# A sparse graph-attention layer: the plan for early edges split over two stages, and tile 30 searched in stage one

### What is the reference?

```python
h0  = jnp.maximum(layernorm(x), 0.0)                    # x: 6144 x 512
h   = jnp.einsum('ni,hif->hnf', h0, W)
s1  = jnp.einsum('hnf,hf->hn', h, a1)
s2  = jnp.einsum('hnf,hf->hn', h, a2)
scores = leaky_relu(s1[:, :, None] + s2[:, None, :], 0.2)
scores = jnp.where(adj[None] > 0, scores, -9e15)
att = softmax(scores, axis=-1)
out = x + elu(heads_side_by_side(jnp.einsum('hnm,hmf->hnf', att, h)))
```

### What was edited?

The plan is no longer a stage. Its part that needs only the found edges is made on VectorE at the end of stage one, and the two products over the lists follow the last projection on TensorE. Its part that needs all projected tiles (bounds, mean row) stands at the head of the edge stage: look-ups wait for the bounds, all gathers for the stored mean row. The searches of tiles 0 to 29 are spread over 45 rounds, not 48; tile 30 is packed in round 45 and searched after, and two more adjacency halves (63 and 64, tiles 31 and 32) are loaded before stage one ends. The edge stage searches tiles 31 to 47.

```diff
 def project_and_scan(...)
-    HB = 3
+    HB, SCANNED = 3, TILES - 3
-    dve_round = spread_over([c for _, _, c in dve_items], TILES)
+    dve_round = spread_over([c for _, _, c in dve_items], SCANNED)
-    act_items = [(t, half) for t in range(EARLY) for half in range(2)]
-    act_round = [max(0, rounds_of[t][0] - 1) for t, half in act_items]
+    act_items = [(t, half) for t in range(EARLY + 1) for half in range(2)]
+    act_round = [max(0, rounds_of[t][0] - 1) for t, half in act_items[:-2]] + [SCANNED, SCANNED]
...
+            for i in range(2 * EARLY + 3, 2 * EARLY + 5):      # sync, after the last round
+                load_adj(sp, sb, adj, i)
...
+            def count_early():                                 # vector
+                dve.wait_ge(sb["cut_step"], cut_count(EARLY))
+                dve.wait_ge(sb["checked"], 2 * EARLY)
...
+                (used, in_rows, degree, in_slots, listed, falling, empty, half, half_sq,
+                 flags, row numbers, column: the plan's operations on found edges)
+            def place_early():
+                dve.wait_ge(lists_placed, 1)
...
+                (neg_centre, list starts and flags from psP)
             rank_last(nc, dve, sb, EARLY - 1)
+            count_early()
+            for n in range(2 * len(segments_of(EARLY))):
+                scan_step(nc, dve, sb, EARLY, n, EARLY)
+            place_early()
...
             for t in range(TILES):                             # tensor
                 turn(t + 1)
                 project(t)
+            pe.wait_ge(degrees_ready, 1)
+            pe.wait_ge(made, 2)
+            nc.tensor.matmul(psP[:, 0], sb["earlier"][:], listed[:], start=True, stop=True)
+            nc.tensor.matmul(psP[:, 1], sb["ones"][:], listed[:], start=True, stop=True).then_inc(lists_placed, 1)

-def plan(nc, sb, table):
...

 def attend_edges(...)
-    dve_items = [(t, n) for t in range(EARLY, TILES) for n in range(2 * len(segments_of(t)))]
+    dve_items = [(t, n) for t in range(EARLY + 1, TILES) for n in range(2 * len(segments_of(t)))]
...
+            nc.gpsimd.memset(mean_row[:, 1, 0:HF], 0.0).then_inc(dummy_set, 1)
+            nc.gpsimd.memset(mean_row[:, 1, HF:TABLE], NEG_BIG).then_inc(dummy_set, 1)
+            pool.wait_ge(mean_stored, 16)                      # gpsimd, before the first gather
...
+            sp.wait_ge(dummy_set, 2)
+            sp.wait_ge(mean_ready, 2)
+            sp.dma_start(table[N:N + 2].rearrange("(o r) d -> o r d", o=1), mean_row).then_inc(mean_stored, 16)
             load_x(0)
...
+            def set_bounds():                                  # vector
+                nc.vector.tensor_reduce(most[:, 0:H], S2(sb)..., AX.X, ALU.max).then_inc(most_ready, 1)
+                nc.vector.tensor_reduce(most[:, H:2 * H], S2(sb)..., AX.X, ALU.min).then_inc(most_ready, 1)
+                own(0)
+                dve.wait_ge(most_turned, 1)
...
+                (hi_lo, ext; mean_row from nodes_summed; bound8, raw, spread, bound, flags)
+                for kind, p0, p1, t0, nt in (("A", 0, 8, 0, 1), ("B", 0, 2, 1, 1), ("B", 2, 12, 2, 10), ("C", 0, 36, 12, 36)):
+                    for src, o in ((S1(sb), 2), (sb["bound"], 2 + H)):
...
+                        nc.vector.tensor_copy(sb["info" + kind][:, p0:p1, s:s + H], part).then_inc(bounds_set, 1)
-            own(0)
+            set_bounds()
             own(1)
             front(0)
...
             def look_up(u):                                    # tensor
...
+                pe.wait_ge(bounds_set, 8)
...
+            pe.wait_ge(most_ready, 2)
+            nc.tensor.transpose(psO[0:H, 1, 0, 0:P], most[:, 0:H], sb["ident"][:])
+            nc.tensor.transpose(psO[0:H, 1, 0, P:2 * P], most[:, H:2 * H], sb["ident"][:]).then_inc(most_turned, 1)
+            nc.tensor.matmul(psO[:, 1, 1], sb["ones"][:], sb["node_sum"][:], start=True, stop=True).then_inc(nodes_summed, 1)
+            pe.wait_ge(extremes_ready, 2)
+            nc.tensor.matmul(psD[:, 1, 0:2 * H], sb["ones"][0:H, :], ext[:], start=True, stop=True).then_inc(extremes_spread, 1)
             look_up(0)
```

More of the change, by code:

```diff
@@ L422, in project_and_scan @@
     scanned_in = {t: r[-1] for t, r in rounds_of.items()}
-    act_items = [(t, half) for t in range(EARLY) for half in range(2)]
-    act_round = [max(0, rounds_of[t][0] - 1) for t, half in act_items]
+    act_items = [(t, half) for t in range(EARLY + 1) for half in range(2)]
+    act_round = [max(0, rounds_of[t][0] - 1) for t, half in act_items[:-2]] + [SCANNED, SCANNED]
+    E = next(k for k, v in enumerate(VISITS) if v.tile >= EARLY)
+    kinds = (("A", 0, 8), ("B", 8, 20), ("C", 20, E))
     assert all(act_round[2 * t] >= scanned_in[t - 2] for t in range(2, EARLY))
@@ L442, in project_and_scan @@
         found = buf("found", [P, 2, SLOTS["A"]])
+        degree, half, listed, empty = (buf(n, [P, E]) for n in ("degree", "half", "listed", "empty"))
+        falling = buf("falling_col", [P, E, DIRECT])
+        in_slots, in_rows = buf("in_slots", [P, EARLY]), buf("in_rows", [P, EARLY])
         psT, psH, psS = psum("psT", [P, 2, KC, P]), psum("psH", [P, 2, HF]), psum("psS", [P, 2, 512])
+        psP = psum("psP", [P, 2, E])
+        filled, made, plan_step, degrees_ready, lists_placed = (sem(n) for n in ("filled", "made", "plan_step", "degrees_ready", "lists_placed"))
         stored = [sem(f"stored{u}") for u in range(HB)]
@@ L521, in crowded, with did, settle @@
                                         -float(STEP), 0.0, ALU.add, ALU.max).then_inc(crowd_done, 1)
+            steps = [0]
+            def did(ins):
+                steps[0] += 1
+                ins.then_inc(plan_step, 1)
+            def settle():
+                dve.wait_ge(plan_step, steps[0])
+            def count_early():
+                flags, at = sb["flags"], 0
+                dve.wait_ge(sb["cut_step"], cut_count(EARLY))
+                dve.wait_ge(crowd_done, len(shares))
+                dve.wait_ge(segments_done, len(searches))
+                dve.wait_ge(sb["checked"], 2 * EARLY)
+                dve.wait_ge(filled, 2)
+                dve.wait_ge(made, 2)
+                used = {}
+                for kind, v0, v1 in kinds:
+                    size = (v1 - v0) * SLOTS[kind]
+                    used[kind], at = keys[:, at:at + size].rearrange("p (v s) -> p v s", s=SLOTS[kind]), at + size
+                    did(nc.vector.tensor_scalar(used[kind], sb["info" + kind][:, 0:v1 - v0, 0:SLOTS[kind]], 0.0, None, ALU.is_gt))
+                did(nc.vector.tensor_reduce(in_rows[:], sb["sums"][:, 0:EARLY], AX.X, ALU.add))
+                settle()
+                for kind, v0, v1 in kinds:
+                    did(nc.vector.tensor_reduce(degree[:, v0:v1], used[kind], AX.X, ALU.add))
+                did(nc.vector.tensor_scalar(in_rows[:], in_rows[:], -64.0 * N, None, ALU.add))
+                settle()
+                did(nc.vector.tensor_tensor(listed[:], degree[:], sb["taken"][:, 0:E], ALU.subtract))
+                did(nc.vector.tensor_reduce(in_slots[:, 0:1], degree[:, 0:8], AX.X, ALU.add))
+                did(nc.vector.tensor_reduce(in_slots[:, 1:2], degree[:, 8:10], AX.X, ALU.add))
+                did(nc.vector.tensor_copy(in_slots[:, 2:EARLY], degree[:, 10:E]))
+                settle()
+                nc.vector.tensor_scalar(listed[:], listed[:], 0.0, None, ALU.max).then_inc(degrees_ready, 1)
+                for v0, v1 in runs(0, E, lambda v: (v.kind, v.direct)):
+                    w = VISITS[v0]
+                    did(nc.vector.tensor_scalar(falling[:, v0:v1, 0:w.direct], sb["info" + w.kind][:, w.place:w.place + v1 - v0, 0:w.direct],
+                                                -1.0, float(N + 1), ALU.mult, ALU.add))
+                did(nc.vector.tensor_scalar(empty[:, 0:1], in_slots[:, 0:1], 0.0, None, ALU.is_equal))
+                did(nc.vector.tensor_scalar(empty[:, 8:9], in_slots[:, 1:2], 0.0, None, ALU.is_equal))
+                did(nc.vector.tensor_scalar(empty[:, 10:E], in_slots[:, 2:EARLY], 0.0, None, ALU.is_equal))
+                dve.wait_ge(degrees_ready, 1)
+                did(nc.vector.tensor_scalar(half[:], listed[:], 0.5, None, ALU.mult))
+                settle()
+                did(nc.vector.tensor_tensor(falling[:, :, 0:1], falling[:, :, 0:1], empty[:].unsqueeze(2), ALU.subtract))
+                did(nc.vector.tensor_tensor(sb["half_sq"][:, 0:E], half[:], half[:], ALU.mult))
+                did(nc.vector.scalar_tensor_tensor(flags[:, 0:EARLY], in_slots[:], 17.0, in_rows[:], ALU.mult, ALU.not_equal))
+                for kind, c in (("A", 8), ("B", 12), ("C", COUNT["C"])):
+                    s = SLOTS[kind]
+                    did(nc.vector.tensor_copy(sb["info" + kind][:, :, s + 1:s + 2], sb["row_no"][:].unsqueeze(2).to_broadcast([P, c, 1])))
+                settle()
+                did(nc.vector.tensor_scalar(sb["column"][:, 0:E], falling[:], float(N + 1), None, ALU.min))
@@ new lines, in place_early @@
+            def place_early():
```

(130 more changed lines are left out.)

### Where does the old version spend its time?

How to read it: one execution, slowest core, us unless ns; L and a number is a source line. 1 busy time by engine, 2 the same in 40 slices (tenths; PEclk the granted TensorE clock), 3 DMA queues, 4 the chain that set the end, 5 groups by cost and what they waited for, 6 DMA issues and landing times.

```text
span 815.1 us, 9242 instructions
## 1 busy us (share of the span) xinstructions
PE 612.9 (75%) x2182; PEld 358.2 (44%) x2182; DVE 687.9 (84%) x2066; ACT 471.3 (58%) x695; POOL 389.5 (48%) x775
## 2 busy tenths in 40 slices
PE   0389788997887887553986697767877759998873
PEld 0255445554444444242553354444444435554442
DVE  4659988999776777564999799999999988999995
ACT  0777788799889899224665454647454213233322
POOL 4544443544332332227777336437375655757610
PEclk9989999999887889755799798786888779999997
DMA  9999988999999999218999999999996766969852
GB/s 275 424 378 353 380 335 321 355 386 420 412 376 415 424 418 423 105 56 311 398 411 415 407 364 397 415 414 389 414 400 204 260 198 212 288 212 299 286 173 103
DMA packets 65130, 269.51 MB, mean 331 GB/s; under 512 B 12145, under 2 KB 12145, under 8 KB 52786
## 3 DMA queue, kind: packets, MB, share of 16 engines
q1 hardware_dynamic: 45314, 203.12, 63.6%
q0 software_dynamic: 19760, 65.78, 23.5%
HBM read 243.49 MB, written 25.37 MB: 330 GB/s over the span
## 4 chain that ended last, share of the span: by engine, by line
DVE 35%; issue 7%; PE 7%; DMA 4%; POOL 1%; ACT 0%; DVEq 0%; POOLq 0%
DVE nodes L1101 11%; DMA nodes<-table,list_column 4%; DVE places L248 4%; PE psO L1240 4%; DVE best L237 3%; DVE agg L1112 3%; PE psO L1246 2%; DVE result L1124 2%; DVE to_row L1071 2%; DVE owner L1035 1%; DVE kept L1117 1%; POOL nodes L937 1%; DVE score L1085 1%; DVE infoC L269 1%; DVE chosen L1051 1%
## 5 line engine op out<-in xcount | busy, mean ns | idle before, releaser
L604 PE MATMUL psH<-sb_W,normedT 128*128 128x512 f32 x384 | 230.0, 691 | 0.0
L1240 PE MATMUL psO<-nodes,ident 128*128 128x512 f32 x276 | 181.8, 751 | 44.5 <-issue 41.2
L227 ACT ACTIVATE packed<-adj_rows,eight 128x3072 uint8<-128x3072 int32 x66 | 188.6, 2858 | 0.8
L932 POOL DMA_INDIRECT nodes<-table,column x138 | 135.8, 984 | 84.7 <-PE psD L1247 43.9
L937 POOL DMA_INDIRECT nodes<-table,list_column x109 | 113.1, 1038 | 86.8 <-DVE list_column L1060 54.2
L1101 DVE TENSOR_TENSOR nodes<-nodes,psW 128x2048 f32<-128x2048 f32 (+4 forms) x66 | 138.6, 2140 | 0.0
L646 POOL TENSOR_TENSOR sb_node_sum<-sb_node_sum,h_rows 128x512 f32<-128x512 f32 x48 | 61.2, 1276 | 155.9 <-ACT h_rows L569 155.9
L1246 PE MATMUL psO<-nodes,to_row 128*128 128x512 f32 x218 | 124.6, 660 | 5.7 <-DVE nodes L1101 5.7
L605 PEld LDWEIGHTS psS<-sb_Wa,normedT 128*128 128x128 f32 x384 | 80.0, 208 | 106.2 <-issue 106.2
L248 DVE FIND_INDEX8 places<-best,packed 128x8 uint32<-128x96 f32 (+6 forms) x240 | 109.8, 465 | 0.0
L237 DVE MAX8 best<-packed 128x8 f32<-128x96 f32 (+6 forms) x240 | 102.7, 459 | 6.4 <-ACT packed L227 6.4
(11 more groups left out here) (177 smaller groups left out, 926.4 us busy)
## 6 DMA issues: line engine op xcount, KB each, us to landing
adj_rows<-in_adj_dram SPq DMA_DIRECT2D x66, 1536.0 KB, 10.4
sb_adj_rows<-in_adj_dram SPq DMA_DIRECT2D x30, 1536.0 KB, 11.1
table<-h_rows SPq DMA_DIRECT2D x48, 260.0 KB, 6.6
sb_x_rows<-in_x_dram SPq DMA_DIRECT2D x48, 256.0 KB, 6.8
kept<-in_x_dram SPq DMA_DIRECT2D x19, 512.0 KB, 7.4
out_dram<-result SPq DMA_DIRECT2D x19, 512.0 KB, 4.0
kept<-in_x_dram SPq DMA_DIRECT2D x10, 256.0 KB, 8.7
out_dram<-result SPq DMA_DIRECT2D x10, 256.0 KB, 7.5
```

What stands on the lines that cost most here:

```text
L227: nc.scalar.activation(words.bitcast(mybir.dt.uint8), sb["adj_rows"][buffer_of(i)][:], ACT.Square, bias=sb["eight"][:], scale=-17.0, accum ...
L604: nc.tensor.matmul(psH[:, t % 2], normedT[:, t % 2, kc], sb["W"][:, kc], start=(kc == 0), stop=(kc == KC - 1))
L932: nc.gpsimd.indirect_dma_start(out=nodes[:, node_at[u] + i * w.direct + j], out_offset=None, in_=table, in_offset=bass.IndirectOffsetOnAxi ...
L1240: nc.tensor.matmul(psO[:, o, to], sb["ident"][:], nodes[:, n0 + q, 0:HF], start=a, stop=False)
```

### What were the times without the change?

| what | value |
|---|---|
| median of 3 runs | 816.31 us (811.47 to 816.85) |
| profiled execution's own time | 816.69 us |
| its span | 815.1 us, 9242 instructions |
| VectorE (DVE) busy | 687.9 us (84%) |
| TensorE (PE) busy | 612.9 us (75%) |
| ScalarE (ACT) busy | 471.3 us (58%) |
| GpSimd (POOL) busy | 389.5 us (48%) |
| DMA | 269.51 MB, mean 331 GB/s |

### What happened to the run time?

The kernel now needs 3.0% more time.

The changed kernel takes 835.22 us (median of 10 runs, 832.42 to 835.84); the kernel before, on the same chips, 809.9 us (median of 10, 806.78 to 816.85). The ratio is 1.0295, 95% interval 1.0263 to 1.0327: 3% slower. The profiled execution took 833.18 us, its span is 831.3 us. The traced execution of the kernel before is one of its longer ones (816.69 us), so the spans differ by 16.2 us where the medians differ by 25.3.

The account below looks back on a forecast made before the run. It saw full transfer queues in stage one, busy VectorE and full transfers in the edge stage, and a gap between. Gains of 1 us (gap), 7.7 us (edge-stage transfers) and a little from stage one made 10 us: 806 us, range 798 to 814.

Parts of the forecast that it names:

- The edge stage: Stage after the gap: 3.1 MB fewer transfers at 409 GB/s save 7.7 us, and tile 30's searches leave VectorE.
- The term of 7.7 us: Edge stage: 3.1 MB less to transfer at 409 GB/s, counted as 7.7 us of gain.
- The gap: Between stage one and edge stage: 14.9 us vanish as a stage; first list gather at 363 against 364.25 us, about 1 won.
- The 7.4 us: End of stage one: tile 30's two halves, 3.1 MB at 424 GB/s, delay the last projection by at most 7.4 us.
- The way to the other side that was named: Stage one grows by over 7.4 us, edge stage keeps its length on VectorE's weighting: 818 us; no separate chance given.

### Why was the prediction wrong?

It forecast 806 us, 798 to 814, and faster by over 1% at 0.60. The kernel takes 835.22 us, 3% slower. The 806 us were 10 us less than 816.31, the median of three runs of the kernel before; over ten runs that median is 809.9 us.

**The edge stage (failed).** The prediction took tile 30 away from the edge stage and booked its 7.7 us of transfers as gain, as though the rest of the stage stayed as it was. It did not look at what the shorter list does to the schedule: 17 tiles, spread by cost over the same 18 rounds, make a tile's last searches fall into the next round. ScalarE has two buffers of packed words, so the pack of tile t waits until tile t - 2 has been searched. That wait now ends at the end of VectorE's own round. ScalarE's program has the next unit's weights behind these packs, so they come late, and VectorE waits for them: a cycle between two engines of which before only one waited. From 380 to 640 us ScalarE's idle time before packs went from none that the profile lists to 104.6 us, VectorE's wait for weights from none to 22.6 us, and eight rounds in the middle of the stage took 136.0 us in place of 116.5.

This is the main cause of the measured outcome, and it is shown both ways. With the searches of the changed kernel spread over 17 rounds, and nothing else altered, it took 809.15 us against 835.22. With only the spread of the kernel before altered, to 19 rounds, it took 836.67 against 810.83: the ratio 1.0295 of the full change. That the mechanism is the wait on the buffer rests on the rule in the code and on the traces, where 28 of the 29 packs that waited (in the changed kernel, and in the kernel before with 19 rounds) started 0.08 to 0.09 us after the last search ended; a third buffer of words, which would take the wait away with the same spread, was not tried.

**The term of 7.7 us (open).** The forecast's main gain was 7.7 us in the edge stage, from the 3.1 MB that it no longer loads. With 17 rounds the traced stretch from the first weighting to the end is 425.2 us (804.3 - 379.09), 7.5 us shorter than before (432.7). But the traced execution of the kernel before is one of its slowest and that with 17 rounds the fastest of its ten: their spans differ by 10.8 us, the medians by only 1.7 (809.15 and 810.83; ratio 0.996). So the traces don't show that the term is right, and the medians leave little room for it.

**The gap (right in sum, not in its parts).** The forecast was a first gather of leftover edges at 363 us, from a stage one longer by 7.4 us and a head of the edge stage of 14 us; it came at 363.87, 0.4 us ahead of before. The head took 13.3 us. The 7.4 us came out as two other things. The prediction counted from 341.72 us as the end of the last projection; the trace has that end at 338.35 us, and the rest went with the last table store and the close of the stage. In the kernel after the projections end 3.1 us later, at 341.43, and the last table store then holds the stage open: it was queued behind the two early halves, 3.1 MB, the stage waits for it, and VectorE was idle for 7.0 us. With those loads issued behind the store (and 17 rounds) that idle time was 1.5 us and the time 804.14 us, 0.9888 of before. So with both repairs the time lies in the range that was forecast for the change itself, 6.7 us under before where 10 had been forecast.

**The way to the other side that was named** was a stage one longer by more than 7.4 us, 818 us. It did not happen: the first gather of leftover edges came no later than before. The time was lost to a wait that the prediction had no term for, though the diff showed its cause: the list of tiles got shorter by one, and the number of rounds stayed at 18. Nothing in the code of the edge stage guards that order. The assertion that stage one has for it would not have helped either: it only asks that a pack stand in no earlier round than the last search it waits for, and here the two stand in the same round.

### What carries over to other kernels?

When work is taken from a list that is spread by cost over a fixed number of rounds, write down the rounds of the items before and after: which producer and which consumer of a buffer stand in the same round now? A wait that had a round of slack may have lost it, and whatever stands behind that wait in the engine's program comes late. Idle time that the profile puts down to "issue", like the 104.6 us here, can be a wait for another engine: where the instruction waits for semaphores in the code, look on the other engines for what ended just before it. And where a stage ends with a wait for its last store, try to issue that store ahead of the loads for the next stage; here that took off 5.0 us.

### What did the runs show of the hardware?

A store of 0.27 MB behind two loads of 1.57 MB each in the same queue landed 7.8 us after its issue and kept a stage open: VectorE was idle for 7.0 us. With the store ahead of the loads it landed after 2.3 us, and VectorE was idle for 1.5 us. For comparison, 3.1 MB at the 409 to 424 GB/s of the full stretches are 7.4 to 7.7 us (an estimate); whether the store waited for all of both loads or shared the transfers with their end was not separated.
